# Attention stream with a lag of four, VectorE copying four of eight tiles, a reordered tail, and slot 1's last sums and the spread of the reciprocal sums on GpSimd

**Profiler page.** How to read it: one execution, slowest core, us unless ns; L and a number is a source line. 1 busy time by engine, 2 the same in 40 slices (tenths; PEclk the granted TensorE clock), 3 DMA queues, 4 the chain that set the end, 5 groups by cost and what they waited for, 6 DMA issues and landing times.

```text
span 486.2 us, 8376 instructions; the slowest of 8 cores (479.0 to 486.2 us)
## 1 busy us (share of the span) xinstructions
PE 444.4 (91%) x2978; PEld 360.6 (74%) x2978; DVE 359.0 (74%) x841; ACT 304.4 (63%) x625; POOL 114.5 (24%) x105
## 2 busy tenths in 40 slices
PE   7889999979999999999987799999899899999980
PEld 6666766757889778989876467667688776989870
DVE  5798888784777646597866988987659655667866
ACT  3459999893844237447564799997584334545552
POOL 1003000022745251021235500000359441001211
PEclk9799999999999999999998999999999999999996
DMA  7589767987700200007487295920610000000002
GB/s 188 190 213 283 185 176 197 250 237 230 260 2 1 66 0 1 1 3 193 131 191 202 86 253 156 250 80 1 188 52 1 0 1 0 1 1 1 1 0 86
DMA packets 29800, 52.98 MB, mean 109 GB/s; under 512 B 2032, under 2 KB 12400, under 8 KB 29680
## 3 DMA queue, kind: packets, MB, share of 16 engines
q1 hardware_dynamic: 29760, 52.45, 39.5%
HBM read 41.96 MB, written 14.68 MB: 117 GB/s over the span
## 4 chain that ended last, share of the span: by engine, by line
PE 67%; DVE 12%; ACT 7%; issue 7%; POOL 4%; DMA 2%; SPq 0%; POOLq 0%; DVEq 0%; ACTq 0%
PE bank L786 13%; PE bank L763 9%; PE bank L937 7%; PE bank L970 6%; PE bank L742 5%; PE bank L926 4%; PE bank L686 4%; ACT probs L1193 3%; PE bank L727 3%; PE bank L745 3%; PE bank L712 2%; PE bank L844 2%; PE bank L858 2%; PE bank L808 2%; DVE masked L1551 2%
## 5 line engine op out<-in xcount | busy, mean ns | idle before, releaser
L1193 ACT ACTIVATE probs<-masked,nmax 128x512 f32<-128x512 f32 x128 | 91.6, 718 | 20.6 <-DVE nmax L1551 20.6
L1551 DVE CUSTOM_DVE_ANT_0 masked<-bank,mask 128x512 f32<-128x512 f32 x128 | 86.3, 686 | 22.4 <-PE bank L926 11.5
L937 PE MATMUL bank<-ident,probs 128*128 128x128 f32 x512 | 77.8, 275 | 10.3 <-ACT probs L1193 7.4
L937 PEld LDWEIGHTS bank<-ident,probs 128*128 128x128 f32 x512 | 59.7, 140 | 29.3 <-issue 14.0
L1430 DVE TENSOR_TENSOR hid_lo<-hid_z_cat,hid_hi 128x512 fp32r<-128x512 f32 x48 | 42.8, 897 | 38.4 <-ACT hid_z_cat L1100 31.0
L926 PE MATMUL bank<-stk 128*128 128x512 f32 x128 | 60.2, 473 | 4.4 <-issue 2.8
L1185 ACT ACTIVATE pT<-bank 128x512 f32<-128x512 f32 x80 | 46.9, 586 | 5.9 <-PE bank L937 5.1
L1092 ACT ACTIVATE hid_hi<-hid_z_cat,vectors 128x512 fp32r<-128x512 f32 x32 | 23.2, 724 | 32.3 <-PE bank L786 31.6
L763 PE MATMUL bank<-stk,v_hi 128*128 128x512 f32 x128 | 41.4, 404 | 0.0
L786 PE MATMUL bank<-v_hi,hid_hi 128*128 128x256 f32 x128 | 36.5, 285 | 1.4 <-DVE hid_lo L1430 1.4
L970 PE MATMUL bank<-pT,vn 128*32 128x256 f32 x512 | 33.8, 385 | 3.7 <-DVE ag L1593 3.7
(11 more groups left out here) (175 smaller groups left out, 1074.0 us busy)
## 6 DMA issues: line engine op xcount, KB each, us to landing
stk<-qk_parts SPq DMA_DIRECT2D x56, 256.0 KB, 6.7
qk_parts<-adjT_raw SPq DMA_DIRECT2D x8, 512.0 KB, 4.8
adjT_raw<-in_adj_turned SPq DMA_DIRECT2D x4, 1024.0 KB, 10.2
v_lo<-whole_V SPq DMA_DIRECT2D x4, 1024.0 KB, 12.0
qk_parts<-pT SPq DMA_DIRECT2D x6, 512.0 KB, 6.8
probs<-in_adj SPq DMA_DIRECT2D x2, 1024.0 KB, 14.1
pT<-in_adj SPq DMA_DIRECT2D x2, 1024.0 KB, 15.1
res<-in_x SPq DMA_DIRECT2D x4, 512.0 KB, 11.7
```

The lines of the kernel that those rows point to most:

```text
L937: last = pe.transpose(bank[:, k * P:(k + 1) * P], PR[:, t % PROBS, k * P:(k + 1) * P], ident[:, :])
L1193: act.activation(PR[:, i % PROBS, :], SM[:, i % MASKED, :], ACT.Exp, scale=-1.0, bias=NMAX[:, i % MASKED:i % MASKED + 1], accum_out=RS[:, ...
L1551: dve.tensor_tensor_reduce(SM[:, i % MASKED, :], banks[4 + i % SCORE_BANKS][:, :], MASK[s][:, b, :], -float(HD) ** -0.5, 3.0e38, ALU.add, ...
```

**Timings so far.**

- time, median of 3 runs: 488.77 us (488.54 to 488.96)
- profiled execution: 487.98 us
- its span on the slowest core: 486.2 us (cores 479.0 to 486.2)
- granted TensorE clock of that core: 0.980
- TensorE matmul busy: 444.4 us (91%)
- VectorE busy: 359.0 us (74%)
- ScalarE busy: 304.4 us (63%)
- GpSimd busy: 114.5 us (24%)
- chain that ended last, by engine: PE 67%, DVE 12%, ACT 7%, issue 7%, POOL 4%, DMA 2%

**Computes.**

```python
# layer 0: attention over the graph, 8 heads of 32
scores = einsum('bhqd,bhkd->bhqk', q, k) / sqrt(32)
scores = where(adj[:, None] > 0, scores, -9e15)
x = layernorm(x + merge_heads(softmax(scores) @ v) @ Wo + bo)
# layer 1
x = layernorm(x + (relu(((1 + eps) * x + adj @ x) @ W1 + b1) @ W2 + b2))
# layer 2: hidden width 1024
x = layernorm(x + (silu(rmsnorm((epsilon * x + adj @ x) @ W1 + b1) * w) @ W2 + b2))
# layer 3: degree-normalised Laplacian L of adj
xn = layernorm(x) * gamma + beta
x = layernorm(x + softplus(xn @ W_self + L @ (xn @ W_neigh)))
```

**Patch.**

- The transposes of a tile follow its scores by four places instead of three, with five buffers of probabilities instead of four. The attention products, the transposes of the spread sums and their copies move one place later.
- VectorE copies transposed tiles 0, 1, 3 and 4 of every set instead of 1, 4 and 7, but only 1 and 4 in the first two sets of a pass. ScalarE copies the others.
- GpSimd spreads the reciprocal sums, from two buffers of reciprocals; VectorE only takes the reciprocals.
- In the first pass, the last sums of slot 1's layer 3 (relu, residual and log) are made by GpSimd, in three operations a half instead of VectorE's two. The last pass keeps them on VectorE.
- At the end of the stream ScalarE keeps the adjacency blocks after the last copies and splits the normalised x at the last place. The split is made in halves, here and in layer 1, and the neighbour sums wait for each half.

```diff
 TILES = SEG_TILES * len(SEGMENTS)
-LAG = 3
+LAG = 4
...
-SCORE_BANKS, MASKED, PROBS = 3, 3, 4
+SCORE_BANKS, MASKED, PROBS = 3, 3, 5
...
-BY_VECTOR = (1, 4, 7)
+BY_VECTOR = (0, 1, 3, 4)
+BY_VECTOR_FIRST = (1, 4)
...
+def by_vector(t):
+
+    return t % SET_TILES in (BY_VECTOR if t >= 2 * SET_TILES else BY_VECTOR_FIRST)
+
+
 def qk_at(i):
...
     for p in range(SETS):
-        first, every = (13, 2) if p < SETS - 1 else (12, 1)
+        first, every = (14, 2) if p < SETS - 1 else (12, 1)
         n, r = divmod(i - SET_TILES * p - first, every)
...
         RS = sb("rs", [P, 2, SET_TILES])
-        RR = sb("rr", [P, SET_TILES])
+        RR = sb("rr", [P, 2, SET_TILES])
...
-        ADJ = [PR[:, :, :], PT[:, 1, 2:4, :, :].rearrange("p j (a h) q -> p (j a) (h q)", h=2)]
+        ADJ = [PR[:, 0:NB, :], PT[:, 1, 2:4, :, :].rearrange("p j (a h) q -> p (j a) (h q)", h=2)]
         STG = [[PT[:, 0, w + 2, :, :].rearrange("p (a h) q -> p a (h q)", h=2).bitcast(F32R) for w in range(2)],
...
         act_exp = signal("act_exp", tiles)
-        act_pT = signal("act_pT", [i for i in tiles if i % SET_TILES not in BY_VECTOR])
+        act_pT = signal("act_pT", [i for i in tiles if not by_vector(i)])
         act_rb = signal("act_rb", range(SETS))
-        act_xh = signal("act_xh", [(L, s) for L in range(2) for s in SLOTS])
+        act_xh = signal("act_xh", [(L, s, h) for L in range(2) for s in SLOTS for h in range(2)])
         act_agg = signal("act_agg", [(L, s, c) for L in (1, 2) for s, c in chunks])
...
         dve_max = signal("dve_max", tiles)
-        dve_pT = signal("dve_pT", [i for i in tiles if i % SET_TILES in BY_VECTOR])
-        dve_recip = signal("dve_recip", [(p, n) for p in range(SETS) for n in range(2)])
+        dve_pT = signal("dve_pT", [i for i in tiles if by_vector(i)])
+        dve_recip = signal("dve_recip", range(SETS))
         dve_attn = signal("dve_attn", range(SETS))
...
         dve_norm = signal("dve_norm", [n for n in norm_blocks if n[0] < 4])
-        dve_xl = signal("dve_xl", [(L, s) for L in range(2) for s in SLOTS])
+        dve_xl = signal("dve_xl", [(L, s, h) for L in range(2) for s in SLOTS for h in range(2)])
...
         dve_pre = signal("dve_pre", blocks)
-        dve_soft = signal("dve_soft", soft_parts)
+        dve_soft = signal("dve_soft", [(0, 0)])
         dve_log = signal("dve_log", [(s, part) for s, part in soft_parts if s])
+        last_soft = signal("last_soft", range(2))
...
         pool_sum = signal("pool_sum", [0])
+        pool_spread = signal("pool_spread", range(SETS))
+        pool_relu = signal("pool_relu", range(2))
+        pool_soft = signal("pool_soft", range(2))
+        pool_log = signal("pool_log", range(2))
         pool_out = signal("pool_out", blocks)
...
             if 0 <= t < TILES:
-                work.append((("pT", t), dve_pT if t % SET_TILES in BY_VECTOR else act_pT, t))
+                work.append((("pT", t), dve_pT if by_vector(t) else act_pT, t))
             if qk_at(i):
                 work.append((("qk", *qk_at(i)), dve_lo, qk_at(i)))
-            if (p := set_at(i, 14)) is not None:
+            if (p := set_at(i, 15)) is not None:
                 work.append((("rb", p), act_rb, p))
...
                     pe.wait_ge(*act_adjT.at(it, (s, NB - 1)))
-                    pe.wait_ge(*dve_xl.at(it, (L - 1, s)))
                     if (it, L, s, c) == (1, 1, 0, 0):
...
                     for m in range(NB):
+                        if c == 0 and m % 2 == 0:
+                            pe.wait_ge(*dve_xl.at(it, (L - 1, s, m // 2)))
                         for n, part in enumerate((XH, XL)):
...
                                 half_qk(it, *qk_at(i - c), c)
-                        if (p := set_at(i, 14)) is not None:
+                        if (p := set_at(i, 15)) is not None:
                             bank = work_bank(("rb", p))
...
-                            pe.wait_ge(*dve_recip.at(it, (p, 1)))
+                            pe.wait_ge(*pool_spread.at(it, p))
                             for b in range(2):
...
-                                for signal_pT, by_vector in ((act_pT, False), (dve_pT, True)):
+                                for signal_pT, by_dve in ((act_pT, False), (dve_pT, True)):
                                     pe.wait_ge(*signal_pT.at(it, max(
                                         t for t in range(SET_TILES * p, SET_TILES * (p + 1))
-                                        if (t % SET_TILES in BY_VECTOR) == by_vector)))
+                                        if by_vector(t) == by_dve)))
                                 pe.wait_ge(*dve_v.at(it, (s, 1), 1 - s))
...
-                    act.wait_ge(*dve_norm.at(it, (L, s, NB - 1)))
-                    act.activation(XH[s], XN[s][:, :, :], ACT.Copy).then_inc(*act_xh.step((L, s)))
+                    for h in range(2):
+                        rows = slice(2 * h, 2 * h + 2)
+                        act.wait_ge(*dve_norm.at(it, (L, s, 2 * h + 1)))
+                        act.activation(XH[s][:, rows, :], XN[s][:, rows, :], ACT.Copy).then_inc(*act_xh.step((L, s, h)))
...
                         t = i - LAG
-                        if 0 <= t < TILES and t % SET_TILES not in BY_VECTOR:
+                        if 0 <= t < TILES and not by_vector(t):
                             act.wait_ge(*pe_pT.at(it, t))
...
                                 act.wait_ge(*spilled[j - 2].at(it, (1, 0), 1))
+                            if it > 1 and SET_TILES <= t < 2 * SET_TILES and j == 1:
+                                act.wait_ge(*pool_log.at(it, 1, 1))
                             act.activation(PT[:, t // SET_TILES % 2, j, :, b % 2 * P:(b % 2 + 1) * P],
...
                                            ).then_inc(*act_exp.step(i))
-                        if (p := set_at(i, 15)) is not None:
+                        if (p := set_at(i, 16)) is not None:
                             cols = slice(p % 2 * D, (p % 2 + 1) * D)
...
                             act.activation(RBS[:, cols], work_bank(("rb", p))[:, cols], ACT.Copy).then_inc(*act_rb.step(p))
-                        if TILES <= i < TILES + NB:
-                            keep_adjT(it, 0, i - TILES)
-                        if i == TILES + 3:
+                        if TILES + LAG <= i < TILES + LAG + NB:
+                            keep_adjT(it, 0, i - TILES - LAG)
+                        if i == STREAM - 1:
                             x_hi(it, 0, 0)
...
                         elif s:
-                            dve.wait_ge(*dve_log.at(it, (1, b // 2)))
+                            dve.wait_ge(*(pool_log.at(it, b // 2) if it < PAIRS else dve_log.at(1, (1, b // 2))))
                         elif b == 0:
...
-                    dve.wait_ge(*act_xh.at(it, (L, s)))
-                    dve.tensor_tensor(XL[s], XN[s][:, :, :], XH[s], ALU.subtract).then_inc(*dve_xl.step((L, s)))
+                    for h in range(2):
+                        rows = slice(2 * h, 2 * h + 2)
+                        dve.wait_ge(*act_xh.at(it, (L, s, h)))
+                        dve.tensor_tensor(XL[s][:, rows, :], XN[s][:, rows, :], XH[s][:, rows, :], ALU.subtract
+                                          ).then_inc(*dve_xl.step((L, s, h)))
...
                     dve.scalar_tensor_tensor(out=PA[s][:, rows, :], in0=PA[s][:, rows, :], scalar=0.0, in1=XN[s][:, rows, :],
-                                             op0=ALU.max, op1=ALU.add).then_inc(*dve_soft.step((s, part)))
+                                             op0=ALU.max, op1=ALU.add
+                                             ).then_inc(*(last_soft.step(part) if s else dve_soft.step((s, part))))
...
                     dve.wait_ge(*act_soft.at(it, (s, part, 2)))
-                    dve.wait_ge(*dve_soft.at(it, (s, part)))
+                    dve.wait_ge(*(last_soft.at(1, part) if s else dve_soft.at(it, (s, part))))
                     total = dve.tensor_tensor(PA[s][:, rows, :], PA[s][:, rows, :], TMP[s][:, rows, :], ALU.add)
...
-                    if i in (2, 3):
-                        residual(it, 1, i - 2)
-                    if i in (4, 5):
-                        add_log(it, 1, i - 4)
                     if i in (6, 7):
...
                         t = i - LAG
-                        if 0 <= t < TILES and t % SET_TILES in BY_VECTOR:
+                        if 0 <= t < TILES and by_vector(t):
                             dve.wait_ge(*pe_pT.at(it, t))
...
                                 dve.wait_ge(*spilled[j - 2].at(it, (1, 0), 1))
+                            if it > 1 and SET_TILES <= t < 2 * SET_TILES and j == 1:
+                                dve.wait_ge(*pool_log.at(it, 1, 1))
                             dve.tensor_copy(PT[:, t // SET_TILES % 2, j, :, b % 2 * P:(b % 2 + 1) * P],
...
                             dve.wait_ge(*act_exp.at(it, SET_TILES * p + SET_TILES - 1))
```

(44 more changed lines are left out.)

**Estimate beforehand.** ScalarE was taken to pace the later sets, VectorE the second pass's start. Sets 3.5, second head 3, first head 1.2 and drains 1 us sum to 8.7; 7.5 taken gave 481.3 us, between 477.0 and 486.0.

**After the run.** The kernel now needs 1.3% less time.

The changed kernel takes 482.34 us (median of 4 runs, 481.75 to 482.85), the kernel before on the same chip 488.75 us: a ratio of 0.9874, with a 95% interval of 0.9855 to 0.9893, or 6.4 us less. On another chip, where the kernel before took 487.04 us, the changed kernel took 481.68 us, a ratio of 0.9875 (0.9831 to 0.9919). The first four experiments ran on a chip whose cores 4 to 7 had a lower granted clock than its cores 0 to 3 in every run of every kernel (mostly about 0.955 against 0.98), so for them the median span of the slowest of cores 0 to 3 is given beside the time.

What follows compares the result with a forecast made beforehand.

Steps and rivals of the forecast that it cites:

- ScalarE's work sets the pace of a later set: Later score sets: eight exponentials, five copies and the spread sums' copy make 8.5 of ScalarE's 8.62 us.
- the fourth copy on VectorE: Later sets: takes 0.48 us off ScalarE per set, costs VectorE 0.6 us less the 0.2 to 0.3 us spread.
- The price of a set: Six later sets of each pass: 0.3 us gained per set, 3.5 us in both passes.
- The head of the second stream: Start of second pass, VectorE the limit: slot 1 operations, copies and spreads leave it, 4.1 us, 3 us counted.
- took 1.2 us off its sum for this: Whole sum: 7.5 of 8.7 us taken, as GpSimd's three operations a part may hold up the statistics.
- The head of the first stream: Start of first pass: VectorE sheds only copies and spreads, 1.2 us gained.
- The drain: End of each pass: reordering, with attention's last product freed, and split conversions give 0.5 us, 1 us in both.
- The way to a slower kernel that the forecast named: TensorE truly limiting and second-pass statistics waiting for GpSimd: lag only lengthens the drain, about 491 us; chance of slower 0.06.

Runs made afterwards that it cites:

- The first four experiments: Changed kernel with three VectorE copies, 491.54 us; lag of three, 500.26; GpSimd's bias additions after two spreads, 484.28; slot 1's last sums on VectorE, 486.53.

**Why the forecast time held while several of its steps did not.**

**The main cause.** The kernel gained 6.4 us because the sets of both streams became shorter, and they became shorter by the lag of four. (A set is eight tiles; six intervals lie between the attention products of sets 0 and 6, and a plain set is one without projections.) The forecast said that ScalarE's work sets the pace of a later set (8.5 of 8.62 us), and that the fourth copy on VectorE is what shortens it. The total came out near (481.3 us forecast, 482.34 measured), but by another cause. With the lag alone added to the kernel before, the six set intervals of the second stream went from 57.20 to 54.20 us; with the whole change they take 54.13 us. With the whole change but the lag back at three they take 59.98 us, and the kernel is 1.3% slower than before. So the lag is worth 3.0 us in that stretch without the other parts and 5.9 us with them. In the kernel's time the lag alone gave less, 1.6 of the 5.4 us that the whole change gave on the same chip, as the end of each stream took most of it back (see the drain). With a lag of three, TensorE comes in its list to the transposes of a tile whose exponential has just ended or not yet, and what stands behind them, the next scores, is late for VectorE and ScalarE. The sign was in the trace before: ten waits of TensorE for an exponential, 3.4 us in the second stream, beside ten of VectorE, 3.9 us. They are short, and the forecast took a ScalarE that was busy 8.53 of 8.62 us for the only bound.

**The price of a set.** The forecast counted 0.3 us for each of twelve sets, 3.5 us. The six intervals gave 3.07 us in the second stream and 3.94 us in the first, 7.0 us: twice as much. Plain sets of the second stream went from 8.62 to about 8.0 us. This term was mis-sized because ScalarE's work was put at 8.5 us: with three copies and a lag of four ScalarE is full at 8.2 to 8.3 us, so 0.2 to 0.3 us of the 8.5 was waiting too short to be listed. The copy of the spread sums, counted at 0.4 us, held ScalarE for 0.46 us before and for 0.26 us with the lag alone. Only from there does the fourth copy count. With three copies in the changed kernel one plain set took 0.1 us more and the other 0.3, and the six intervals 0.55 us more in one stream and 0.25 in the other; with the fourth, TensorE is full too (7.98 of 7.98 us). At the lag of three the changed kernel's sets took 9.11 us, longer than the 8.62 us before. It has VectorE's four copies in the pattern 0, 1, 3, 4 and the spread on GpSimd, for which TensorE didn't wait there, so the pattern is the likelier cause; another pattern was not tried.

**The head of the second stream** (from its first masked tile to set 0's attention product). The forecast counted 3 us for taking the last sums, copies and spreads off a VectorE that was full there (14.8 of 15 us). The head went from 25.79 to 25.59 us: nothing. VectorE does get free, but its statistics need those sums, and GpSimd makes each half in three operations of 1.3 to 1.5 us, where VectorE has two of 0.6 us start to start. VectorE stood 1.3 to 2.3 us at the statistics, and over this stretch TensorE's granted clock was 0.84 on six of the eight cores, where it had been 1.00 on seven, with a projection matmul at 0.63 instead of 0.40 us. Those six cores took 25.4 to 26.0 us, the other two 24.6. With the sums back on VectorE and all else as changed, the clock stays at 1.00 on every core and the head takes 24.76 us, 0.8 to 1.1 us less than in the changed kernel. But three variants that keep the sums on GpSimd, measured on the same chip as this one, took 24.57, 24.59 and 25.25 us, with two to five cores that lost clock instead of seven. So what the sums on GpSimd cost is about 1 us on the cores where the clock falls; in the kernel's time it can't be seen. The forecast took 1.2 us off its sum for this; nearly the whole 3 us was due. The Trainium skill, Perfetto Trace Analysis, Optimizing GPSIMD Operations, says to prefer other engines where possible, as GpSimd is generally slower; this case's traces agree, with 1.29 against 0.69 us for the same addition of 128x512.

**The head of the first stream.** The forecast counted 1.2 us of gain; the head went from 25.05 to 25.48 us on one chip, and took 28.24 us on another. This step failed on a wait that it did not look for. Each engine runs its list in order, and the first spread stands behind GpSimd's additions to the residual, which wait for the load of x and began at 38.5 to 45.3 us. TensorE stopped for the spread up to 3.9 us on the slowest core. With those additions moved behind the spreads of sets 0 and 1 and nothing else touched, the head took 24.27 us, against 27.2 to 27.7 us in three other variants on the same chip, and the kernel took 484.28 us where the kernel before took 494.04, a ratio of 0.980. The changed kernel's ratio, 0.987, is from two other chips.

**The drain** (what is left of a stream after set 6's product). The forecast counted 0.5 us of gain a stream. From set 6's product to set 7's the time fell from 4.32 to 3.46 us, and from there to the first neighbour sums it rose from 0.19 to 1.36 us, so that the two together lost 0.3 us against before. But beside the lag it matters who copies the last tile. With the lag alone, where VectorE copies it and the tail is not reordered, the interval from set 6 to set 7 took 5.39 us in one stream and 7.01 in the other. With the reordered tail and VectorE copying tile 7 of the last set it took 6.88 and 5.78 us, 12.7 us in all against 12.4, as that copy stands behind the normalisation in VectorE's list and TensorE waits 2.5 us for it. With ScalarE copying it, TensorE waits 0.8 us. So it is the copy that saved the drain; what the reordering gave was not measured by itself. In drain and last interval together the changed kernel is 4.6 us over both streams ahead of the lag alone, which is the largest difference between its 1.25% and the lag's 0.45%.

**The sum.** Forecast were 3.5 us in the sets, 4.2 us in the heads, 1 us in the drains, less 1.2 us. Measured were 7.0 us in the sets, about nothing in the heads (0.2 us gained in one, 0.4 lost in the other), 0.3 us lost in each drain, and 0.6 us gained behind the second stream. The errors cancelled: the time of 481.3 us was right by luck as much as by its reasons. The way to a slower kernel that the forecast named, TensorE truly full before, is ruled out by its 7.98 us a set now; the wait for GpSimd that it named with it did come.

**What to carry to other kernels.**

When several engines hand tiles on to one another in a ring, each is nearly full and each shows many waits of a few tenths, first give the ring one more buffer and one more place of lag: it costs memory, moves no work, and shows which engine's work is the true bound. Here that alone gave 3 us in six sets, and 1.6 us of the kernel's time. Count the drain apart, as each place of lag lands there on whatever that engine's list holds next. Before work goes to an idle engine, look at two things: what stands ahead of it in that engine's list and what that waits for, and who needs the result and how long the slower engine takes for it.

**What was not expected of the hardware.**

- A gap of 2.07 and one of 1.30 us in TensorE's work on one core were followed by a lower granted clock (0.84 over 22 us) and matmuls of 0.63 instead of 0.40 us, and six cores with this clock took about 1 us longer over the head than the two with gaps of 1.11 and 1.31 us (clock 1.00) and 1.82 and 1.29 us (0.92). Such a gap doesn't always bring the clock down: with the lag of three a core with gaps of 2.17 and 1.62 us kept 1.00.
- GpSimd's additions, which wait for the load of x, began between 38.5 and 45.3 us on the eight cores of one execution. Where they began 18 to 19 us after the core's first masked tile, TensorE waited 3.0 to 3.9 us for the spread behind them; where it was 14.8 us, not at all.
